# Three stages over the edges of a graph layer become one pass over a ring of gathered groups

## The chip, the cores and the metric

One core of one Trainium2 chip runs the whole program. The metric is the device time of one execution in microseconds (us); the time of a kernel is the median of its runs.

## What is computed

One layer for 6250 nodes with 256 channels and 100000 edges sorted by destination. Only the graph attention matters here; it has 4 heads of 64 channels.

```python
Q, K, V = (enh @ W + b for each of q, k, v)          # per node, 4 heads x 64
mod_k = K[src] + 0.2 * rel[:, None, :]               # per edge
scores = jnp.einsum('ehd,ehd->eh', Q[dst], mod_k) / D ** 0.5
seg_max = jax.ops.segment_max(scores, dst, num_segments=N)
ex = jnp.exp(scores - seg_max[dst])
denom = jax.ops.segment_sum(ex, dst, num_segments=N)
agg = jax.ops.segment_sum((ex / denom[dst])[:, :, None] * V[src], dst, num_segments=N)
```

Beside it stand a linear-attention mixer (keys and values of all nodes give one 64x64 matrix per head, which then acts on every node) and a mixture of 8 experts after a gelu layer.

## The kernel before

The program is a row of stages; between two of them all engines meet. PE is the matmul engine, DVE the vector engine, ACT the scalar engine, POOL GpSimd, SP the engine that only issues transfers.

- `stage_project` normalises the nodes and makes Q (kept in SBUF as three bf16 parts, `q3`), K and V (written to HBM as `kv_d`, 2 KB a node).
- `stage_tiles` cuts the sorted edges into tiles of 128 edges, each belonging to one block of 128 destination nodes. 832 tile places in 104 rows of 8. A second table (`items`) pairs the tiles of a block for the weighted sums.
- `stage_scores` runs over 208 groups of 4 tiles. POOL gathers the source rows of K and V, one indirect DMA of 128 rows a tile (L721), into a ring of 8 groups. PE makes the relation term from a one-hot of the edge's type (L858) and the query term from a one-hot of the destination (L867), 12 matmuls each a group. DVE adds, multiplies and reduces (L771, L776, L781) and makes the one-hots (L730, L732). ACT stores the V half of each group back to HBM in edge order (`v_d`) and keeps the scores in SBUF. Four groups carry one step of the mixer (L743, L820, L824). A gather of an even group waits until the q products of four groups before are done.
- `stage_softmax` turns all scores so that edges lie along rows, scans for the segment maxima forwards and backwards, subtracts, takes the exponential and turns them back. It also folds the mixer into one matrix `z` (L1045) and makes the mixer's products of six of the 13 node quads (L994).
- `stage_aggregate` runs over 440 items of two tiles. SP loads V by item, POOL (L1275) and ACT (L1248) multiply it by the weights, DVE makes a one-hot of the destination (L1309), PE multiplies both (L1362), DVE adds the result to `sums` (L1333). Four PSUM banks hold results.
- `stage_nodes` divides by the denominators, applies the output projection and the mixer's products of the other quads (L1780), and starts the experts; `stage_tail` runs the experts.

Each engine's instructions run in program order. What sets the order inside the three edge stages is the order of the code and semaphores between engines.

Of the kernel before, what the change touches and what calls it, by code (L numbers as in the profile page):

```python
# [34 lines left out]
TS_ROWS = 104  # L35
TS_COLS = 8
T = TS_ROWS * TS_COLS
ITEMS = 440
IT_ROWS = 110
IT_COLS = ITEMS // IT_ROWS  # L40
# [5 lines left out]

# [19 lines left out]

# [279 lines left out]
def stage_tiles(nc, A, M, R):  # L346

    with ExitStack() as ctx:  # L350
# [22 lines left out]
        blk_i = sb("t_blk_i", [TS_ROWS, TS_COLS], I32)  # L373
# [10 lines left out]
        pairs = sb("t_pairs", [P, RBLK])  # L384
        first_item = sb("t_first_item", [P, RBLK + 1])
        item_off = sb("t_item_off", [P, RBLK])
        item_delta = sb("t_item_delta", [P, RBLK])
        item_no = sb("t_item_no", [IT_ROWS, IT_COLS])
        item_begun = sb("t_item_begun", [IT_ROWS, IT_COLS, RBLK])
        item_skip = sb("t_item_skip", [IT_ROWS, IT_COLS, RBLK])  # L390
        item_blk = sb("t_item_blk", [IT_ROWS, IT_COLS])
        item_base = sb("t_item_base", [IT_ROWS, IT_COLS])
        item_tile = sb("t_item_tile", [IT_ROWS, IT_COLS])
        item_i = sb("t_item_i", [IT_ROWS, 2, IT_COLS], I32)
        total_ps = ctx.enter_context(nc.psum_tensor("t_total_ps", [P, RBLK], F32))
        turn_ps = [ctx.enter_context(nc.psum_tensor(f"t_turn_ps{b}", [P, 4, P], F32)) for b in range(4)]
        names = "counted totals number_set placed stored steps turned back table_in src_set dst_set type_set local_set local_stored seg_set cleared items_set"
# [7 lines left out]
        def _(sp):  # L405

            sp.wait_ge(S["placed"], 1)
            sp.dma_start(R["blk"].rearrange("(p k) -> p k", p=TS_ROWS), blk_i[:]).then_inc(S["stored"], 16)
            sp.wait_ge(S["stored"], 16)
            sp.dma_start(M["blk"][:], R["blk"].rearrange("(a n) -> a n", a=1)).then_inc(S["table_in"], 16)  # L410

            sp.wait_ge(S["items_set"], 2)
            sp.dma_start(R["items"].rearrange("k (p c) -> p k c", p=IT_ROWS), item_i[:]).then_inc(S["table_in"], 16)

            for name, tile, ready in (("type", type_b, "type_set"), ("local", local_b, "local_stored")):
                sp.wait_ge(S[ready], 1)
# [18 lines left out]
        def _(dve):  # L435
            st = Steps(dve, S["steps"])

            def then(ins):
# [9 lines left out]
            then(nc.vector.tensor_scalar(room_i[:], room[:], float(P - 1), None, ALU.add))  # L448
            then(nc.vector.tensor_scalar(room_i[:], room_i[:], 7, None, ALU.arith_shift_right))
            then(nc.vector.tensor_scalar(tiles[:], room_i[:], 1.0, None, ALU.max))  # L450
# [6 lines left out]
            dve.wait_ge(S["number_set"], 2)  # L457
# [9 lines left out]
            nc.vector.tensor_copy(blk_i[:], blk[:]).then_inc(S["placed"], 1)  # L467
            nc.vector.tensor_scalar(start_i[:], start[:], float(E), None, ALU.min).then_inc(S["placed"], 1)

            then(nc.vector.tensor_scalar(room_i[:], tiles[:], 1.0, None, ALU.add))  # L470
            then(nc.vector.tensor_scalar(room_i[:], room_i[:], 1, None, ALU.arith_shift_right))
            st.mark(nc.vector.memset(first_item[:, 0:1], 0.0))
            then(nc.vector.tensor_copy(pairs[:], room_i[:]))
            then(nc.vector.tensor_tensor_scan(first_item[:, 1:], M["ones"][:, 0:RBLK], pairs[:], 0.0, ALU.mult, ALU.add))
            then(nc.vector.scalar_tensor_tensor(out=item_off[:], in0=first_item[:, 0:RBLK], scalar=-2.0,
                                                in1=first_tile[:, 0:RBLK], op0=ALU.mult, op1=ALU.add))
# [397 lines left out]
NQ = NBLK // QUAD  # L874


MIXED = range(3, 9)


def full(q):  # L880
# [1388 lines left out]
```

## Time and profile before

| | us |
|---|---|
| median of 3 runs (lowest, highest) | 2430.98 (2426.83, 2432.63) |
| profiled execution, first to last instruction | 2688.0 |
| of it project, tiles | 166.4, 28.2 |
| scores, softmax, weighted sums | 1335.4, 50.5, 423.5 |
| nodes, tail | 374.0, 310.0 |

The profiled execution has no time of its own beside its span, which is 257 us longer than the median of the runs. An engine's busy time is what its instructions took; idle time before an instruction is given with what ended it ("remote" is a semaphore whose sender the profile doesn't name, "issue" a time in which nothing that the profile shows was waited for). DVE's instructions overlap a little, so a row of them is shorter than the sum of its parts.

### The profile page before, as it was taken

The page shows a single profiled execution, that of the slowest core. Times are in us where ns is not written, and L with a number is a line of the kernel's source. Part 1 is how long each engine was busy: PE and PEld are TensorE (multiplying, and loading weights), DVE is VectorE, ACT ScalarE, POOL GpSimd, SP SyncE. Part 2 cuts the span into 40 slices and gives each one's busy share as a digit, 9 for nine tenths or more (in the row PEclk, how much of TensorE's full clock was granted, in tenths as well). Part 3 has the DMA queues.
Part 4 walks back from the last instruction along what each step waited for, and adds up shares of the span by engine and source line. Part 5 has one row for each costly group of instructions (what it writes and reads, how often), then busy time and mean ns, then how long its engine had stood idle before and what let it go on. Part 6 is the DMA issues. An engine that isn't in the chain of part 4 may idle for free. (4 is left out here: it accounts for less than half of the span.)

```text
span 2688.0 us, 50400 instructions
## 1 busy us (share of the span) xinstructions
PE 2053.3 (76%) x11356; PEld 1424.0 (53%) x11357; DVE 1812.8 (67%) x3157; ACT 866.2 (32%) x2796; POOL 1455.5 (54%) x1358
## 2 busy tenths in 40 slices
PE   8945666666666666665666679999987999969997
PEld 4523443443443344343344457777775556558886
DVE  6864677777777777777777878788878787441121
ACT  4530111101101111111111267777763555542221
POOL 4646556666566566566566237777766444113432
PEclk9976777777777777777777889999999999989999
DMA  6648888888888888888889958888864463375441
GB/s 217 224 149 258 272 283 285 282 295 285 287 286 289 288 284 289 287 283 289 291 281 288 248 206 291 280 280 276 281 216 136 143 224 132 120 275 181 167 159 61
DMA packets 388110, 649.78 MB, mean 242 GB/s; under 512 B 40234, under 2 KB 235950, under 8 KB 387924
## 3 DMA queue, kind: packets, MB, share of 16 engines
q1 hardware_dynamic: 200132, 277.43, 31.4%
q0 software_dynamic: 77824, 262.55, 31.1%
q10 hardware_dynamic: 110096, 109.07, 11.6%
q8 instruction: 32, 0.52, 0.1%
q14 instruction: 26, 0.21, 0.0%
HBM read 471.00 MB, written 178.83 MB: 242 GB/s over the span
## 5 line engine op out<-in xcount | busy, mean ns | idle before, releaser
L721 POOL DMA_INDIRECT s_kv<-kv_d,s_index x832 | 792.6, 953 | 528.7 <-issue 230.3
L867 PE MATMUL s_q_ps<-q,s_is_dst 128*128 x2496 | 426.5, 319 | 240.8 <-issue 217.0
L867 PEld LDWEIGHTS s_q_ps<-q,s_is_dst 128*128 128x128 bf16 x2496 | 262.0, 110 | 350.8 <-issue 279.0
L1362 PE MATMUL a_sum_ps<-a_w,a_is_dst 128*128 128x260 f32 x1760 | 403.1, 387 | 20.6 <-DVE sums L1333 11.9
L771 DVE TENSOR_TENSOR s_key<-s_kv,s_rel_ps 128x1024 f32<-128x1024 f32 x208 | 252.6, 1214 | 241.3 <-remote 233.4
L1275 POOL TENSOR_TENSOR a_w<-a_v,a_w 128x512 f32<-128x512 f32 x220 | 299.3, 1366 | 165.9 <-ACT a_w L1232 107.1
L1362 PEld LDWEIGHTS a_sum_ps<-a_w,a_is_dst 128*128 128x128 f32 x1760 | 328.0, 191 | 95.7 <-issue 25.1
L776 DVE TENSOR_TENSOR s_key<-s_key,s_q_ps 128x1024 f32<-128x1024 f32 x208 | 253.9, 1221 | 95.5 <-remote 76.2
L671 ACT COPY scores<-s_part 128x32 f32 (+1 forms) x104 | 22.6, 218 | 864.0 <-DVE s_part L781 716.2
L1248 ACT ACTIVATE a_w<-a_v,a_w 128x64 f32<-128x64 f32 x1100 | 285.7, 335 | 3.6 <-DMA a_v<-v_d 3.6
L1309 DVE SCALAR_TENSOR_TENSOR a_is_dst<-node_of,first_node,a_col_ps 128x256 f32<-128x256 f32 x440 | 208.6, 475 | 82.7 <-PE a_sum_ps L1362 64.9
L781 DVE TENSOR_REDUCE s_part<-s_key 128x16 f32<-128x1024 f32 x208 | 253.7, 1220 | 10.7
L820 PE MATMUL s_mv_ps<-s_mixed 128*128 128x128 f32 x416 | 107.9, 441 | 184.4 <-issue 121.0
L2140 PE MATMUL e_y_ps<-wd,e_ht 128*128 x896 | 204.1, 382 | 10.7 <-ACT e_ht L2001 10.7
L820 PEld LDWEIGHTS s_mv_ps<-s_mixed 128*128 128x128 f32 x416 | 92.6, 327 | 211.0 <-issue 138.0
L858 PEld LDWEIGHTS s_rel_ps<-rel,s_is_kind 64*128 64x128 bf16 x2496 | 103.0, 103 | 167.7 <-issue 167.2
L1333 DVE TENSOR_TENSOR sums<-sums,a_sum_ps 128x260 f32 x440 | 183.2, 416 | 7.5 <-PE a_sum_ps L1362 6.9
L1795 PE MATMUL h_h_ps<-n_x2t,h_w 128*128 128x512 f32 (+1 forms) x416 | 187.2, 573 | 0.2 <-ACT h_ht L1559 0.2
L2140 PEld LDWEIGHTS e_y_ps<-wd,e_ht 128*128 128x128 f32 x896 | 166.7, 191 | 34.3 <-issue 13.7
L858 PE MATMUL s_rel_ps<-rel,s_is_kind 64*128 64x64 bf16 x2496 | 135.5, 203 | 54.3 <-issue 51.2
L2093 DVE TENSOR_TENSOR e_y<-e_y_ps,bd 128x256 f32<-128x256 f32 x56 | 23.6, 421 | 217.9 <-PE e_y_ps L2140 126.6
L1953 POOL DMA_INDIRECT e_xh<-xh_d,near x56 | 53.5, 955 | 139.4 <-DVE e_res L2097 101.3
(308 smaller groups left out, 2879.8 us busy)
## 6 DMA issues: line engine op xcount, KB each, us to landing
a_v<-v_d SPq DMA_DIRECT2D x440, 256.0 KB, 3.7
v_d<-s_kv ACTq DMA_DIRECT2D x208, 512.0 KB
s_local<-local_d SPq DMA_DIRECT2D x106, 256.0 KB
xh_d<-h_hid SPq DMA_DIRECT2D x24, 1024.0 KB, 7.5
s_kind<-type_d SPq DMA_DIRECT2D x212, 64.0 KB
s_kv<-kv_d,s_index POOLq DMA_INDIRECT x832
kv_d<-pkv SPq DMA_DIRECT2D x50, 256.0 KB, 2.0
wd<-in_L_ffn_Wd SPq DMA_DIRECT2D x8, 1024.0 KB, 11.9
```

What stands on the lines that cost most here:

```text
L721: nc.gpsimd.indirect_dma_start(out=kv[:, g * GROUP + b, :], out_offset=None, in_=R["kv"], in_offset=bass.IndirectOffsetOnAxis(ap=index[:, ...
L771: nc.vector.tensor_tensor(by_head(key[:, b]), by_head(kv[:, g * GROUP:(g + 1) * GROUP, 0:C]), rel_ps[b][:, 0:GROUP, None, :].broadcast_to( ...
L776: nc.vector.tensor_tensor(key[:, b], key[:, b], q_ps[b][:], ALU.mult).then_inc(S["qr_free"], 1)
L781: nc.vector.tensor_reduce(part[:, h, b * GROUP:(b + 1) * GROUP, :].rearrange("p u h -> p (u h)"), key[:, b].rearrange("p u (h d) -> p (u h ...
L820: ins = nc.tensor.matmul(mv_ps[:, pair], mvs[:, pair], mks[:, pair], start=True, stop=True)
L858: ins = nc.tensor.matmul(rel_ps[b][:, u, :], is_kind[half, h, u * P:(u + 1) * P], M["rel3"][half, j, :], start=(j == 0), stop=(j == 2))
L867: ins = nc.tensor.matmul(q_ps[b][:, u, :], is_dst[:, h, e], M["q3"][:, bass.ds(regs[g % GROUPS * GROUP + u], 1), j, :] .rearrange("p a c - ...
L1248: ins = nc.scalar.activation(w[:, g % WRING, u, at], v[:, g, u, at], ACT.Copy, scale=w[:, g % WRING, u, C + hd:C + hd + 1])
L1275: nc.gpsimd.tensor_tensor(heads(w[:, at, mine, 0:C]), heads(v[:, g, mine, :]), w[:, at, mine, C:, None].broadcast_to([P, len(tiles), H, D] ...
L1309: nc.vector.scalar_tensor_tensor(out=is_dst[:, g % WRING, 2 * k:2 * k + 2, :], in0=node_of[:, bass.ds(tile[j], 2)][:, :, None].broadcast_t ...
L1362: ins = nc.tensor.matmul(sum_ps[(g * PAIRS + k) % BANKS][:], is_dst[:, g % WRING, 2 * k + u, :], w[:, g % WRING, 2 * k + u, :], start=(u = ...
L2140: ins = nc.tensor.matmul(y_ps[n % 2][:, b, :], ht[:, n % 2, c, b * P:(b + 1) * P], wd[:, bass.ds(regs[b], 1), c, :].rearrange("p a n -> p ...
```

## The change

`stage_scores`, `stage_softmax` and `stage_aggregate` become `stage_edges`, and a short `stage_join` folds the mixer. A block of nodes now gets a whole number of tile pairs, so there are 880 tile places: 220 groups of 4, in 55 chunks of 16 tiles. The loop has 20 steps a turn, one group a step. In step s POOL gathers group s+3 and weighs group s-5, DVE makes the scores of group s, PE sums group s-6. The gathered V stays in a ring of ten groups and is weighed in place; nothing is stored and loaded again. After each chunk, PE turns its scores, DVE scans them, and a chain on POOL carries the maximum of a segment that crosses tiles; a node block that reaches into the next chunk has its sums multiplied by a factor for the new maximum. The sums use one PSUM bank, and a group's two halves follow each other. The mixer's small steps move from DVE to POOL. `stage_tiles` drops the item table and writes masks for the scans to HBM. `stage_nodes` makes the mixer's products of all quads (`MIXED = range(0, 0)`).

```diff
-TS_ROWS = 104
+TS_ROWS = 110
...
+            nc.vector.tensor_scalar(mask[:], mask[:], -1.0, BIG, ALU.add, ALU.mult).then_inc(S["masks_ready"], 1)
...
+RG = 10
+CHUNK_T = 16
+NGROUP = T // 4
+BODY = 20
...
+LAG = 6
...
+        ACT_TILES = {g: range(0, 2 if g % 4 in (0, 2) else 1) for g in range(BODY)}
+        POOL_TILES = {g: range(ACT_TILES[g].stop, GROUP) for g in range(BODY)}
...
-                    pool.wait_ge(S["index_ready"], i * RING + g + 1)
-                    pool.wait_ge(v_out[g], i * 16)
-                    pool.wait_ge(S["key_added"], i * RING + g + 1)
-                    if g % 2 == 0:
-                        pool.wait_ge(S["qr_done"], i * RING + g + 4)
...
+            def gather(s, i):
+                g = s % RG
+                since(pool, "index_ready", i * BODY + s + 1)
+                since(pool, "summed", 2 * (i * BODY + s - RG) + 2)
...
+            def weigh(s, i):
+                b = s - 5
+                since(pool, "ex_ready", 2 * (i * 5 + b // 4 + 1))
...
+                nc.gpsimd.tensor_tensor(by_head(kv[:, mine, C:]), by_head(kv[:, mine, C:]),
+                                        kv[:, mine, C - H:C, None].broadcast_to([P, len(tiles), H, D]), ALU.mult
+                                        ).then_inc(S["pool_done"], 1)
...
+            def add(a, k, i):
+                n = (i * BODY + a) * 2 + k
+                since(dve, "summed", n + 1)
+                since(dve, "added", n)
...
+                nc.vector.scalar_tensor_tensor(out=at, in0=at, scalar=M["keep"][:, bass.ds(n, 1)], in1=sum_ps[:, 0:AGG],
+                                               op0=ALU.mult, op1=ALU.add).then_inc(S["added"], 1)
...
+                nc.vector.tensor_tensor(hot[:, b % 2], M["col"][:, None, :].broadcast_to([P, GROUP, P]),
+                                        M["place"][:, bass.ds(n * GROUP, GROUP), None].broadcast_to([P, GROUP, P]),
+                                        ALU.is_equal).then_inc(S["hot_done"], 1)
...
+            def aggregate(a, k, i):
...
+                since(pe, "added", 2 * n + k)
...
-MIXED = range(3, 9)
+MIXED = range(0, 0)
```

POOL in the scores loop before: gathers only (`s_kv` is the ring, `s_index` the source nodes).

```order
L721 DMA s_kv<-kv_d,s_index 128x512 x4
L714 REGISTER_ALU
L721 DMA s_kv<-kv_d,s_index 128x512 x4
L714 REGISTER_ALU
L718 REGISTER_ALU
L721 DMA s_kv<-kv_d,s_index 128x512 x8
```

POOL in the new loop, the last step of a chunk and the first of the next (`s_carry`, `s_drop`, `s_run_f`, `s_run_b`, `s_ends` belong to the chain of maxima, `s_rr`, `s_vkv`, `s_mixed` to the mixer).

```order
L823 TENSOR_TENSOR s_kv<-s_kv 128x2x256 [waits s_ex_ready]
L857 TENSOR_SCALAR s_rr<-s_ss 128x16 [waits s_ss_ready,s_rkv_ready]
L860 TENSOR_TENSOR s_vkv<-s_rr 128x8 [waits s_rr_ready]
L813 DMA s_kv<-kv_d,s_index 128x512 [waits s_index_ready,s_summed]
L813 DMA s_kv<-kv_d,s_index 128x512 x3
L823 TENSOR_TENSOR s_kv<-s_kv 128x3x256 [waits s_ex_ready]
L833 TENSOR_TENSOR s_carry<-s_run_f,s_record 1x64 [waits s_ends_run,s_chain_back]
L835 TENSOR_TENSOR s_carry<-s_run_b,s_record 1x64
L836 TENSOR_TENSOR s_drop<-s_run_f,s_run_b 1x4
L838 COPY s_ends<-s_run_f 1x4
L841 TENSOR_SCALAR s_drop<-s_drop,s_record 1x4 [waits s_chained]
L866 TENSOR_TENSOR s_mixed<-s_mixed,s_rkv 128x512 [waits s_rkv_ready]
```

What moved: the weighing of the later stage, the chain and three mixer operations now stand between POOL's gathers.

DVE in the scores loop before, one group with the mixer's addition into `dots`.

```order
L771 TENSOR_TENSOR s_key<-s_kv,s_rel_ps 128x1024
L774 REGISTER_ALU
L776 TENSOR_TENSOR s_key<-s_key,s_q_ps 128x1024
L780 REGISTER_ALU
L781 TENSOR_REDUCE s_part<-s_key 128x16
L738 TENSOR_TENSOR dots<-dots,s_mv_ps 128x512
```

DVE in the new loop, the second step of a chunk (the output named `q` is `sums`, which lies in the memory of `q3`; `s_turn_ps` is the PSUM bank of the small transposes, `s_hot` the node one-hot).

```order
L980 SCALAR_TENSOR_TENSOR q<-q,keep,s_sum_ps 128x260
L904 TENSOR_TENSOR s_kv<-s_kv,s_q_ps 128x4x256
L1013 TENSOR_TENSOR dots<-dots,s_mix_ps 128x512
L912 TENSOR_REDUCE s_part<-s_kv 128x4x4
L947 SCALAR_TENSOR_TENSOR s_most<-s_mask,s_turn_ps,s_most 64x128
L951 SCALAR_TENSOR_TENSOR s_most<-s_mask,s_turn_ps,s_most 64x128
L955 TENSOR_TENSOR s_score<-s_turn_ps,s_most 64x128
L988 TENSOR_TENSOR s_hot<-col,place 128x512
L980 ISA
L980 SCALAR_TENSOR_TENSOR q<-q,keep,s_sum_ps 128x260
L885 TENSOR_SCALAR s_is_dst<-s_local,lane 128x1024
L887 TENSOR_SCALAR s_is_kind<-s_kind,lane 128x512
```

What moved: additions, node one-hots and the shift of the scores stand between the products of the scores.

## Rows read from the trace of the kernel before

**Rows 1.** Busy time by stage: project, tiles, scores, softmax, weighted sums, nodes, tail.
```profile
core 0: us, PE busy (x) PEld busy (x) DVE busy (x) ACT busy (x) POOL busy (x), PEclk, DMA share, GB/s
0.00:166.40 166.40, 152.94 (x510) 81.55 (x511) 123.69 (x369) 82.76 (x205) 90.24 (x112) 1.00 0.66 219
166.40:194.60 28.20, 3.93 (x18) 3.16 (x18) 20.59 (x56) 5.48 (x5) 8.79 (x10) 0.50 0.27 62
194.60:1530.00 1335.40, 844.34 (x5828) 534.97 (x5828) 971.38 (x1149) 153.87 (x520) 792.56 (x832) 0.75 0.89 282
1530.00:1580.50 50.50, 39.14 (x190) 32.41 (x190) 44.17 (x57) 33.56 (x40) 2.81 (x4) 0.89 0.53 182
1580.50:2004.00 423.50, 403.13 (x1760) 327.99 (x1760) 332.72 (x882) 327.06 (x1540) 299.28 (x220) 0.99 0.82 273
2004.00:2378.00 374.00, 347.14 (x1606) 211.87 (x1606) 248.65 (x474) 190.32 (x323) 151.99 (x66) 0.97 0.45 155
2378.00:2688.00 310.00, 262.66 (x1444) 232.10 (x1444) 71.56 (x170) 73.16 (x163) 109.79 (x114) 0.94 0.48 170
```

**Rows 2.** Groups on POOL: count, busy us, mean ns, idle before and its ends.
```profile
L721 POOL DMA_INDIRECT s_kv<-kv_d,s_index x832 | 792.6, 953 | 528.7 <-issue 230.3 <-remote 215.1 <-PE s_q_ps L867 65.4
L1275 POOL TENSOR_TENSOR a_w<-a_v,a_w 128x768 f32<-128x768 f32 x165 | 241.9, 1474 | 77.4 <-ACT a_w L1232 71.9 <-DMA a_v<-v_d 2.5
L1275 POOL TENSOR_TENSOR a_w<-a_v,a_w 128x512 f32<-128x512 f32 x55 | 57.4, 1044 | 88.5 <-DMA a_v<-v_d 53.3 <-ACT a_w L1232 35.2
...
L256 POOL TENSOR_TENSOR pqr<-pqf,q 128x512 f32<-128x512 f32 x25 | 29.0, 1159 | 3.8 <-POOL q L253 2.9
...
L424 POOL IOTA t_number<- 104x8 f32 x1 | 0.1, 138 | 1.2 <-POOLq L69 1.2
```

**Rows 3.** Timeline in scores, PE and POOL: start, us, what, idle before.
```profile
913.64 0.37 PE L867 MATMUL s_q_ps<-q,s_is_dst 128*128 x1 [1.82 <-issue]
...
915.33 0.95 POOL L721 DMA_INDIRECT s_kv<-kv_d,s_index  x1 [2.75 <-remote]
916.58 0.95 POOL L721 DMA_INDIRECT s_kv<-kv_d,s_index  x1 [0.31 <-issue]
```

**Rows 4.** Timeline at the end of scores: the last gather and the last instruction.
```profile
1503.23 0.95 POOL L721 DMA_INDIRECT s_kv<-kv_d,s_index  x1 [0.30 <-issue]
...
1529.34 0.22 ACT L671 COPY scores<-s_part 128x32 f32<-128x32 f32 x1 [9.61 <-DVE s_part L781]
```

**Rows 5.** Timeline in scores, DVE: two groups without a wait.
```profile
901.99 1.22 DVE L771 TENSOR_TENSOR s_key<-s_kv,s_rel_ps 128x1024 f32<-128x1024 f32 x1 [3.06 <-remote]
...
906.35 1.20 DVE L771 TENSOR_TENSOR s_key<-s_kv,s_rel_ps 128x1024 f32<-128x1024 f32 x1
...
909.98 1.21 DVE L743 TENSOR_REDUCE s_ss<-s_mixed 128x16 f32<-128x1024 f32 x1
```

**Rows 6.** Timeline in weighted sums, DVE: an addition and the one-hot after it.
```profile
1703.63 0.41 DVE L1333 TENSOR_TENSOR sums<-sums,a_sum_ps 128x260 f32 x1
1703.96 0.47 DVE L1309 SCALAR_TENSOR_TENSOR a_is_dst<-node_of,first_node,a_col_ps 128x256 f32<-128x256 f32 x1
```

**Rows 7.** Groups on DVE near to its new operations.
```profile
L738 DVE TENSOR_TENSOR dots<-dots,s_mv_ps 128x512 f32<-128x512 f32 x52 | 35.2, 677 | 0.4 <-remote 0.4
...
L1103 DVE TENSOR_TENSOR_SCAN m_most<-m_new,m_score 104x1024 f32<-104x1024 f32 x4 | 9.1, 2284 | 0.0
...
L1124 DVE TENSOR_TENSOR_SCAN m_run_f<-m_gate_f,m_ends_t 4x104 f32<-4x104 f32 x1 | 0.4, 361 | 0.0
```

**Rows 8.** Groups on DVE in softmax: a compare and a mask pass of 1024 columns.
```profile
L1094 DVE TENSOR_TENSOR m_new<-segment 104x1023 f32<-104x1023 f32 x1 | 1.2, 1225 | 0.0
L1095 DVE TENSOR_SCALAR m_new<-m_new 104x1025 f32<-104x1025 f32 x1 | 0.8, 773 | 0.0
```

**Rows 9.** Timeline in softmax, which starts at 1530.0: the mixer's matrix `z`.
```profile
1542.07 0.60 ACT L1045 ACTIVATE z<-x_z_ps 128x512 f32<-128x512 f32 x1
```

**Rows 10.** Group on PE in nodes: the mixer's products of 25 blocks.
```profile
L1780 PE MATMUL n_swap_ps<-z,n_xnt 128*128 128x256 f32 x100 | 22.7, 379 | 0.0
```

More of the change, by code:

```diff
@@ L580, in stage_scores @@
         is_kind = sb("s_is_kind", [P, 2, GROUP * P], BF16)
-        key = sb("s_key", [P, 2, GROUP, C])
-        part = sb("s_part", [P, RING // 2, HALF, H])
+        hot = sb("s_hot", [P, 2, GROUP, P])
+        part = sb("s_part", [P, H, CHUNK_T])
+        R64 = H * CHUNK_T
+        mask = sb("s_mask", [R64, MLEN])
+        record = sb("s_record", [1, RECORD])
+        ahead = sb("s_ahead", [R64, P])
+        most = sb("s_most", [R64, P])
+        score = sb("s_score", [R64, P])
+        ends = sb("s_ends", [1, H, CS])
@@ L598, in stage_scores @@
[L598 to L602 removed]
+        q_ps = [ps(f"s_q_ps{b}", [P, GROUP, C]) for b in range(2)]
+        rel_ps = ps("s_rel_ps", [P, 2 * GROUP, D])
+        mix_ps = ps("s_mix_ps", [P, MI])
@@ L608, in _, with steps_of, has, mixing @@
+        def steps_of(last):
+            return range(BODY + LAG + 2 if last else BODY)
+        def has(s, off, first, last):
+            return not (first and s + off < 0) and not (last and s + off >= BODY)
+        def mixing(s, off, first, last):
+            return not (first and s + off < 0) and not (last and s + off >= 0)
         @block.sync
         def _(sp):
-            def rows_of(h, n):
-                sp.dma_start(local[:, h, :], row(R["local"], n)).then_inc(rows_in[h], 16)
+            def rows_of(pair, n):
+                h = pair % 2
+                sp.dma_start(local[:, h, :], R["local"][bass.ds(n, 1), :].broadcast_to([P, 2 * GROUP * P])
+                             ).then_inc(rows_in[h], 16)
@@ new lines, in body @@
+            def body(i, first, last):
+                for s in steps_of(last):
+                    if has(s, 4, first, last):
+                        indices(s + 4, i, first)
+                    if s % 4 == 1 and has(s, -2, first, last):
+                        exponentials(s, i)
+                    if has(s, -5, first, last):
+                        weigh(s, i)
+                    mixer(s, i, first, last)
+            for g in range(4):
+                indices(g, 0, True)
+            turns(act, body)
@@ new lines, in _, with before, looped @@
+            st.mark(nc.vector.tensor_copy(at(LN, CHUNK_T)[:, :, 0:CHUNK_T - 1], tall(link[:, 1:], CHUNK_T - 1)))
+            st.settle()
+            nc.vector.memset(both[:, 0:1], 0.0).then_inc(S["records_ready"], 1)
+            def before():
+                held["blk"] = [dve.snap(r, min_val=0, max_val=RBLK - 1) for r in blk_at]
+            def looped(i, first, last):
+                if not first:
+                    before()
+                body(i, first, last)
+            turns(dve, looped)
@@ L811, in _ @@
+            dve.wait_ge(S["added"], 2 * NGROUP)
         @block.tensor
         def _(pe):
[L813 to L821 removed]
@@ new lines, in _, with looped @@
+            relations(0, 0, 0)
+            queries(0, 0, 0, GROUP)
+            relations(0, 0, 1)
+            pe.wait_ge(S["straddle_in"], 1)
+            nc.tensor.matmul(turn_ps[:, 0:NCHUNK], M["ones"][0:1, :], first_row[:], start=True, stop=True).then_inc(S["straddle_in"], 1)
+            def looped(i, first, last):
+                if not first:
+                    held["blk"] = [pe.snap(r, min_val=0, max_val=RBLK - 1) for r in at_block]
+                body(i, first, last)
+            turns(pe, looped)
@@ L1371 @@
+            act.wait_ge(S["z_read"], 1)
 LANES = 32
```

1262 lines of the change are left out of this document (590 added, 672 removed).

## The prediction

> **What bounds the kernel now.** I read the busy time by stage first. Three stages are what the change replaces: scores (1335.4 us), softmax (50.5) and weighted sums (423.5); the other four keep their work [rows 1]. In the weighted sums PE is the bound: 403.1 of 423.5 us busy at a granted clock of 0.99 [rows 1]. In scores no engine is full: DVE 971 us, PE 844, POOL 793 of 1335 [rows 1]. The timeline says why POOL is nearer to its limit than it looks: a gather (128 rows of 2 KB) takes 0.95 us and the next starts 0.30 us later, so the pitch is 1.25 us and a group of four costs 5.0 us [rows 2, 3]. The 832 gathers thus fill 1040 us of the stage; POOL's remaining gaps are waits of some 2.7 us, and just ahead of them PE crawls through single matmuls, with up to 1.8 us of idle that no other engine ends [rows 3]. A gather waits for the q products of four groups earlier, so PE's crawl holds POOL.
>
> **The trace is 257 us longer than the runs** (2688.0 against a median of 2431.0). I ask which stage could be that much shorter. Weighted sums, nodes and tail hold PE busy for 403 of 424, 347 of 374 and 263 of 310 us [rows 1]; scores alone has room. Without PE's crawl POOL's pitch would set it: 1040 us, plus 26 us from the last gather (1503.2) to the stage's end (1529.6) [rows 4], makes 1066; 1335 less 257 is 1078. The two agree, so I count scores at 1078 us in an unprofiled run, bound by POOL, and the three replaced stages at 1078 + 50.5 + 423.5 = 1552 us. Predicted is the unprofiled median; a profile of the changed kernel may again be longer.
>
> **The change, part by part.** The new loop has 220 groups of 4 tiles (880 tiles, against 832, as each block now gets whole pairs), in 55 chunks of 4 groups. It takes away the store of the values, their reload, the softmax stage, and the separate sums. But nothing leaves POOL or DVE for another engine: POOL's gathers and POOL's weighing, which were in two stages, now stand in one queue, and so do DVE's key products and its additions. I sum each queue for one chunk.
>
> *POOL*: 16 gathers x 1.25 = 20.0 us [rows 2, 3]. Weighing: two groups of 3 tiles at 1.474 and two of 2 tiles at 1.044, 5.04 us [rows 2] (before, one group in four had 2 tiles, now one in two: ScalarE takes more). Seven small operations (the chain of maxima, two for the mixer): between 0.14 us, the smallest POOL row, and 1.16, a 128x512 product; I take 0.25, as they have 4 to 64 columns on one partition or 8 to 16 on 128: 1.75. The mixer's 128x512 product, moved here from DVE: 1.16 [rows 2]. Sum 28.0 us. No row shows what follows a gather if it isn't a gather: its 0.30 us gap may be hidden by the product, which would take off 4 x 0.30 and leave 26.8; I keep the gap, as every gap after a gather in the loop has it.
>
> *DVE*: the key sum, product, reduction and one-hots of two groups run from 901.99 to 909.98, 7.99 us, so 16.0 per chunk [rows 5]. Eight additions at the pitch of 0.33 us that they have beside their neighbours, 2.7 [rows 6]. Four compares of 128x512 for the node one-hots: nearest is a 128x512 sum, 0.68 alone, about 0.6 in a row, 2.4 [rows 7]. Two scans of 128 columns: from 0.36 us for 104 columns and 2.28 for 1024, 0.4 each, 0.8 [rows 7]. Small steps at the chunk's ends 0.7; the three 64x128 shifts 0.8; rescaling 4 and 256 columns 0.55 (a 260-column addition takes 0.42 [rows 6]); loading eight block numbers 0.5, of which there is no row (0 to 1.2). Mixer: two 128x512 reductions, the sum into dots, a reciprocal, 1.95 [rows 7]. Together 26.4 us. Then the order: the two halves of a group's sum share one PSUM bank, so the second half's matmuls start when DVE has added the first. After steps 0 and 2 of a chunk DVE's next instruction but a short one is that second addition, and it must sit through 4 matmuls (403.13 / 1760 = 0.23 us each [rows 1], 0.92) and two hand-overs, 1.1 and 0.6 us. DVE: 28.1 us.
>
> *PE*: 844.3 / 208 = 4.06 us a group for scores and mixer, 403.1 / 220 = 1.83 for the sums [rows 1], 23.6 a chunk, with transposes some 25.
>
> So POOL (28.0) and DVE (28.1) are both full and wait for each other: chain for DVE's scans, shift for the chain, weighing for the exponentials, gathers for sums that DVE has freed. I take 28.8 us a chunk, the larger sum and 2%: 55 x 28.8 = 1584 us. With the drain of the old loop and one gather ahead (26 + 1 us [rows 4]) the stage is 1611.
>
> *Around it.* The tiles stage loses the item table, which lay beside the edge gathers, and gains at its end three compares of 1024 columns (1.23 us each [rows 8]), a pass over 3080 columns (2.3, three times 0.77 [rows 8]) and a 1.4 MB store that is waited for (about 5): +11. A stage that folds the mixer stays from softmax; there z was ready 12.7 us after its start [rows 9], so 14. Nodes now makes the mixer products of six row groups that softmax had made: 24 blocks x 22.7 / 25 = 22 us on PE [rows 10], which is busy 93% there [rows 1]: +22. DMA loses the 0.5 MB store per group and the reload; its share was 0.89 in scores [rows 1], so gathers land no later than now.
>
> Sum: 1611 + 11 + 14 + 22 = 1658 against 1552, +106 us: **2537 us**, 4.4% slower. The break-even is (1552 - 27 - 47) / 55 = 26.9 us a chunk; each 1 us per chunk moves the time by 55 us.
>
> A rule against the change: before, the matmul sums, the column numbers and the products that DVE read beside POOL's weighing came from PSUM, and POOL's 3-tile product took 1.474 us [rows 2]. Now the node one-hots, the shifts and the rescaling read two operands from SBUF. The Trainium skill (SBUF — State Buffer, Who interferes with whom) says that such an operation and a GpSimd operation that reads SBUF shut each other out for a whole instruction. No row here shows it. By the rows I leave it at nothing; by the rule it is the third rival.
>
> **Rivals.**
> 1. *Faster*: the 0.30 us between gathers is not POOL's own, or is hidden. Then POOL needs at most 26.8 us and down to 16 x 0.95 + 8 = 23, and DVE decides, without the waits of the second halves if PE is ahead: 26.4 x 55 = 1452, total 2405. It decides below 26.9 us a chunk. For it: the gap is the same 0.30 everywhere, as a queue's would be. Against: 832 x 1.25 fits the unprofiled scores stage, and the waits are built into the order.
> 2. *PE's order*: at the scores stage's clock of 0.75 [rows 1] the sums cost 1.83 x 0.99 / 0.75 = 2.42 us a group and PE 27 us a chunk with transposes; it also waits for eight additions, some 0.5 us each, with the next q products queued behind: 31 us, 2658. For it: PE now has three jobs in one queue. Against: the clock was 0.96 and more where PE was busier [rows 1].
> 3. *The lock*: one compare per weighing waits or makes POOL wait, 4 x 0.68 = 2.7 us a chunk: 31.5 us, 2685.
>
> **How the numbers follow.** Forecast (27.2 to 30 us a chunk) 0.55, rival 2 0.14, rival 3 0.08, rival 1 0.17, no change 0.06. A measurement of this kernel tells about 0.3% from no change. Faster is rival 1; slower is the forecast with rivals 2 and 3, 0.77. The range reaches from just inside rival 1 (26.6 us a chunk, 2416) to rivals 2 and 3 (2680), and leaves out about 0.2. The forecast's own range is 2450 to 2605.
>
> **What would show it.** In the new loop: a gather pitch of 1.25 us and POOL busy or issuing in over 95% of a 28 to 29 us chunk; DVE idle under 2 us a chunk, ended by PE's sum matmuls; DMA share well under 0.89; z some 14 us after the loop; nodes some 20 us longer. I am wrong if a gather after a product starts without the 0.30 us gap, if PE crawls in the unprofiled runs too, or if the chunk is ended by a chain from scores to weights that neither queue's sum contains.

## The result: 16% slower, and the loop runs at no engine's pace

| | us |
|---|---|
| before, median (lowest, highest) | 2430.8 (2426.8, 2432.6) |
| after, median (lowest, highest) | 2831.2 (2824.4, 2832.8) |
| after / before, 95% interval | 1.164, 1.162 to 1.166 |
| predicted | 2537, range 2416 to 2680 |

The profiled execution of the changed kernel has a span of 2822.6 us, so this time the profile and the runs agree, and stages can be compared with the sum that the prediction made. Busy time by stage; the columns are those of [rows 1], the rows are tiles, the new loop, join, nodes:

```profile
169.20:209.50 40.30, 5.92 (x20) 3.78 (x20) 22.93 (x51) 9.60 (x7) 9.71 (x9) 0.50 0.28 79
209.50:2103.00 1893.50, 1402.26 (x8282) 939.67 (x8282) 1417.29 (x2309) 627.29 (x2065) 1293.90 (x1525) 0.82 0.55 152
2103.00:2118.50 15.50, 7.33 (x24) 5.45 (x24) 0.00 (x0) 1.61 (x2) 1.31 (x3) 0.70 0.60 187
2118.50:2514.20 395.70, 370.34 (x1702) 231.10 (x1702) 240.68 (x474) 196.89 (x335) 152.31 (x66) 0.97 0.44 147
```

Against [rows 1], tiles took 12.1 us more (forecast 11), join 15.5 (14), nodes 21.7 more (22). The miss is in one number: the loop took 1893.5 us where 1611 stood in the sum; without the 27 us of its ends that is 33.9 a chunk against 28.8. In it no engine is full: PE is busy 74%, DVE 75%, POOL 68%. The stretch from 300 to 2000 us (columns as above; 802 gathers, so 50.1 chunks), and two groups of POOL in it (columns as in [rows 2]):

```profile
300.00:2000.00 1700.00, 1278.00 (x7592) 859.22 (x7590) 1291.22 (x2096) 587.99 (x1916) 1182.36 (x1397) 0.83 0.55 155
```

```profile
L813 POOL DMA_INDIRECT s_kv<-kv_d,s_index x802 | 800.9, 999 | 306.7 <-issue 212.3 <-PE s_sum_ps L1142 52.9 <-ACT s_index L739 41.5
...
L823 POOL TENSOR_TENSOR s_kv<-s_kv 128x768 f32<-128x768 f32 x201 | 254.9, 1268 | 185.0 <-ACT s_kv L757 182.3
```

POOL's busy time there is 1182.4 us (23.6 a chunk), and the gaps of its gathers add 4.2: 27.8, where the forecast had 28.0. DVE's is 1291.2, 25.8 a chunk (forecast 26.4 before waits). So both queues' sums were right, and 6 us a chunk of waits stand on top. The largest waits of PE, DVE and POOL for another engine in the same stretch (engine and line <- who ended the wait: us in all, times, longest):

```profile
PE s_sum_ps L1142 <- DVE q L980: 218.6, 173, 4.4
DVE q L980 <- PE s_sum_ps L1142: 212.5, 195, 2.5
...
POOL s_kv L823 <- ACT s_kv L757: 182.3, 49, 4.6
...
PE s_turn_ps L1174 <- ACT s_factor L749: 123.8, 50, 2.6
DVE dots L1013 <- PE s_mix_ps L1199: 86.2, 48, 2.7
```

Two stories can be read there. PE and DVE wait for each other at the one PSUM bank of the sums: 4.4 and 4.2 us a chunk. And POOL waits 3.6 us a chunk for exponentials, once in each chunk. The timeline of one chunk shows what these come from (start, us, what, [idle before]):

```profile
1000.62 0.30 POOL L833 TENSOR_TENSOR s_carry<-s_run_f,s_record 1x64 f32<-1x64 f32 x1
...
1001.66 0.31 POOL L841 TENSOR_SCALAR s_drop<-s_drop,s_record 1x4 f32<-1x4 f32 x1 [0.18 <-POOL s_ends L838]
...
1003.13 2.05 PE L1199 MATMUL s_mix_ps<-s_mixed 128*128 128x128 f32 x8 [0.64 <-POOL s_mixed L866]
...
1004.97 1.49 PE L1126 MATMUL s_q_ps<-q,s_is_dst 128*128 x6
...
1006.25 1.12 PE L1142 MATMUL s_sum_ps<-s_kv,s_hot 128*128 128x260 f32 x4
...
1007.30 0.22 PE L1166 MATMUL s_turn_ps<-ident,s_carry 1*64 1x1 f32 x2
...
1007.89 0.35 DVE L947 SCALAR_TENSOR_TENSOR s_most<-s_mask,s_turn_ps,s_most 64x128 f32<-64x128 f32 x1 [0.86 <-PE s_turn_ps L1167]
...
1009.16 1.28 ACT L747 ACT_TABLE_LOAD   x1 [14.03 <-DVE s_score L955]
...
1011.01 0.25 PE L1174 MATMUL s_turn_ps<-ident,s_score 64*128 64x64 f32 x1 [2.51 <-ACT s_factor L749]
...
1011.77 1.04 POOL L823 TENSOR_TENSOR s_kv<-s_kv 128x512 f32<-128x512 f32 x1 [3.81 <-ACT s_kv L757]
```

POOL has the chunk's carry ready at 1001.97. PE turns it 5.3 us later, because the mixer's product, q products and a group's sums stand before it in PE's queue. Shift, a table load, exponential and the turn back follow, and at 1011.77, 9.8 us after the carry, POOL can weigh. Between the two POOL had one product and four gathers to do, and idled 3.81 us. PE meanwhile stood 2.51 us at the turn back, with sums, mixer and the next q products behind it.

### The profile page after: what moved, and what is told of

It is laid out like the page before. It is cut to its first block and busy times, and to the rows that moved or that the text cites. A ratio compares the mean times of both kernels' runs of the same rounds, so it can differ in the third digit from the quotient of the medians.

```text
span 2822.6 us, 47713 instructions
## 1 busy us (share of the span) xinstructions
PE 2202.1 (78%) x11982; PEld 1494.6 (53%) x11983; DVE 1876.2 (66%) x3373; ACT 992.2 (35%) x2776; POOL 1657.3 (59%) x1829
## 3 DMA queue, kind: packets, MB, share of 16 engines
q0 software_dynamic: 81792, 275.21, 33.9%
## 5 line engine op out<-in xcount | busy, mean ns | idle before, releaser
L1142 PE MATMUL s_sum_ps<-s_kv,s_hot 128*128 128x260 f32 x1760 | 567.4, 452 | 257.2 <-DVE q L980 251.7
L1142 PEld LDWEIGHTS s_sum_ps<-s_kv,s_hot 128*128 128x128 f32 x1760 | 348.7, 220 | 352.5 <-issue 304.2
L823 POOL TENSOR_TENSOR s_kv<-s_kv 128x512 f32<-128x512 f32 x220 | 279.1, 1270 | 204.7 <-ACT s_kv L757 201.8
L980 DVE SCALAR_TENSOR_TENSOR q<-q,keep,s_sum_ps 128x260 f32 x440 | 211.2, 480 | 254.6 <-PE s_sum_ps L1142 249.6
L769 ACT ACTIVATE s_kv<-s_kv 128x64 f32<-128x64 f32 x1320 | 336.6, 337 | 5.1
L912 DVE TENSOR_REDUCE s_part<-s_kv 128x16 f32<-128x1024 f32 x220 | 268.4, 1220 | 16.8
L896 DVE TENSOR_TENSOR s_kv<-s_kv,s_rel_ps 128x1024 f32<-128x1024 f32 x220 | 257.8, 1212 | 25.5 <-issue 25.5
L904 DVE TENSOR_TENSOR s_kv<-s_kv,s_q_ps 128x1024 f32<-128x1024 f32 x220 | 265.4, 1206 | 0.8
L1177 PE MATMUL s_mix_ps<-wmix,s_xnt 128*128 128x512 f32 x400 | 244.4, 743 | 0.0
L2049 DVE TENSOR_TENSOR e_y<-e_y_ps,bd 128x256 f32<-128x256 f32 x56 | 23.6, 421 | 216.7 <-PE e_y_ps L2096 216.7
L988 DVE TENSOR_TENSOR s_hot<-col,place 128x512 f32<-128x512 f32 x220 | 149.3, 679 | 0.0
## 6 DMA issues: line engine op xcount, KB each, us to landing
wd<-in_L_ffn_Wd SPq DMA_DIRECT2D x8, 1024.0 KB, 12.1
```

The costliest lines, as they stand in the source:

```text
L769: ins = nc.scalar.activation(at, at, ACT.Copy, scale=kv[:, slots.start + u, C - H + hd:C - H + hd + 1])
L823: nc.gpsimd.tensor_tensor(by_head(kv[:, mine, C:]), by_head(kv[:, mine, C:]), kv[:, mine, C - H:C, None].broadcast_to([P, len(tiles), H, D ...
L896: nc.vector.tensor_tensor(by_head(mine), by_head(mine), rel, ALU.add).then_inc(S["key_added"], 1)
L904: nc.vector.tensor_tensor(mine, mine, q_ps[s % 2][:], ALU.mult).then_inc(S["mul_done"], 1)
L912: nc.vector.tensor_reduce(part[:].rearrange("p h t -> p t h")[:, t0:t0 + GROUP, :], by_head(kv[:, tile_range(s), 0:C]), AX_X, ALU.add).the ...
L980: nc.vector.scalar_tensor_tensor(out=at, in0=at, scalar=M["keep"][:, bass.ds(n, 1)], in1=sum_ps[:, 0:AGG], op0=ALU.mult, op1=ALU.add).then ...
```

## The experiments

Each is an edit of the changed kernel (2831 us) unless it says otherwise. Times are medians; the ratio is to the kernel before, with its 95% interval.

**Was the forecast's start right?** One run on the kernel before, as the prediction counted its scores stage at 1078 us where the trace had 1335.

```diff
+                    for b in range(6):
+                        nc.gpsimd.memset(idle[:, b * 16:(b + 1) * 16], 0.0).then_inc(S["idled"], 1)
+                    pool.wait_ge(S["idled"], (i * RING + g) * 6 + 6)
```

> The kernel before with six small stores to memory by POOL after each group of gathers, and a wait for the last. The prediction held the scores loop to be bound by POOL's gathers in a run without profile (5.0 of 5.2 us a group). If so, six stores of 0.15 to 0.25 us, less a gap of 0.30 that they may hide, cost 0.6 to 1.2 us a group, 208 groups: +125 to +250 us, 2555 to 2680. If PE, DVE or the transfers bind it, up to 2450.

2659.5 us (1.094, 1.092 to 1.096): +229 us, or 1.10 a group. In the timeline of its POOL a group takes 6.0 us. Between a group's last gather and the next one lie 1.25 us where a gap of 0.30 had been: six stores of 0.33 us in all, and the wait for the last of them. (The row names DVE's key sum for that wait, but this had ended 0.6 us before; in other groups the same wait is put down to the stores, to another engine or to none.)

```profile
706.28 0.94 POOL L722 DMA_INDIRECT s_kv<-kv_d,s_index  x1 [0.30 <-issue]
707.21 0.33 POOL L726 MEMSET s_idle<- 1x16 f32 x6
708.47 0.95 POOL L722 DMA_INDIRECT s_kv<-kv_d,s_index  x1 [0.92 <-DVE s_key L776]
```

The profile of this run is as long as its runs (2659.2), and its scores stage goes from 196.7 to 1497.5 us, 1301. Less 229 that is 1072 for the kernel before: scores was bound by POOL, and the base of the forecast's sum holds.

**One suspect at a time.** A second PSUM bank for the sums (q products in a ring of three one-bank halves); no table loads in the loop; one more step between scores and weights; less weighing on POOL.

```diff
-        q_ps = [ps(f"s_q_ps{b}", [P, GROUP, C]) for b in range(2)]
-        sum_ps = ps("s_sum_ps", [P, 512])
+        q_ps = [ps(f"s_q_ps{b}", [P, 2, C]) for b in range(3)]
+        sum_ps = [ps(f"s_sum_ps{b}", [P, 512]) for b in range(2)]
...
-                since(pe, "added", 2 * n + k)
+                since(pe, "added", 2 * n + k - 1)
```

> The changed kernel with a second PSUM bank for the sums: the q products go into a ring of three one-bank halves, and the bank that this frees takes the second half of each group's sum, so PE need not wait for DVE's first addition. Changed kernel: 2831 us, 34.3 us a chunk. Theory 1, the handing over of one bank: DVE waits 212.5 us in 1700 us for PE's sums (4.3 us a chunk) and PE 218.6 for DVE's additions (4.4); with two banks most of both goes, 3.5 to 4.3 us a chunk: 2595 to 2640. Theory 2, the chain from scores over exponentials to weights: these waits are only where its lateness shows, and they move elsewhere: 2770 to 2831. Theory 3, POOL's queue is full: 2831.

2839.7 us (1.171, 1.166 to 1.175): nothing gained. The waits of PE for additions are gone from the list and those of DVE for sums fell to 116.3, yet the other story's waits grew:

```profile
POOL s_kv L826 <- ACT s_kv L760: 210.3, 48, 4.9
...
DVE dots L1018 <- PE s_mix_ps L1204: 121.4, 48, 4.6
...
DVE q L985 <- PE s_sum_ps L1147: 116.3, 164, 1.3
```

```diff
-                    nc.scalar.activation(skv[:], vkv[:], ACT.Sqrt).then_inc(S["skv_ready"], 1)
+                    nc.scalar.activation(skv[:], vkv[:], ACT.Copy).then_inc(S["skv_ready"], 1)
```

> The mixer's square root on ScalarE becomes a copy (so the mixer's values are wrong), which removes both table loads of 1.28 us in a chunk. Theory 2: the load ahead of the exponential lies in the chain, 55 x 1.28 = 70 us: 2760. Theory 1: PE stands 1.28 us less behind the exponentials, of which some is taken back at the next addition: 2790 to 2831. Theory 3: 2831.

2887.0 us (1.188, 1.186 to 1.191): slower by 56, against every theory. The kernel leaves out the mixer's root, so it is a probe and no candidate.

```diff
-LAG = 6
+LAG = 7
...
-                        gather(s + 3, i)
+                        gather(s + 2, i)
...
-                b = s - 5
+                b = s - 6
```

> One more step between scores and weights: group s-6 is weighed and s-7 summed in step s (s-5 and s-6 before), the turned exponentials come at the end of PE's step, and the gathers run two groups ahead in place of three. Theory 2: POOL's 182.3 us of waits for exponentials in 1700 (3.7 us a chunk) and PE's 123.8 (2.5) go; they lie beside each other, so 2.5 to 3.7 us a chunk: 2630 to 2690. Theory 1: PE no longer stands behind the exponentials but still behind the additions: 1 to 2 us a chunk, 2720 to 2780. Theory 3: 2831, or slower, as gathers have a step less to land.

2965.3 us (1.221, 1.217 to 1.225): slower by 134, though POOL no longer waits for exponentials at all. Here something new shows. The same DVE instructions take longer, in groups of the changed kernel:

```profile
L887 DVE TENSOR_SCALAR s_is_kind<-s_kind,lane 128x512 bf16<-128x512 bf16 x100 | 34.6, 346 | 0.0
...
L947 DVE SCALAR_TENSOR_TENSOR s_most<-s_mask,s_turn_ps,s_most 64x128 f32<-64x128 f32 x50 | 17.4, 348 | 48.4 <-PE s_turn_ps L1167 48.4
```

and of the run with the lag:

```profile
L887 DVE TENSOR_SCALAR s_is_kind<-s_kind,lane 128x512 bf16<-128x512 bf16 x94 | 115.4, 1227 | 0.0
L947 DVE SCALAR_TENSOR_TENSOR s_most<-s_mask,s_turn_ps,s_most 64x128 f32<-64x128 f32 x47 | 73.6, 1566 | 30.9 <-PE s_turn_ps L1167 30.9
L938 DVE TENSOR_TENSOR_SCAN s_run_f<-s_record,s_ends 1x68 f32<-1x68 f32 x47 | 53.1, 1131 | 0.0
```

Its timeline shows beside what: a one-hot of 0.35 us that starts ahead of POOL's product ends when the product has ended.

```profile
445.06 0.95 POOL L813 DMA_INDIRECT s_kv<-kv_d,s_index  x1 [0.30 <-issue]
...
445.44 2.23 DVE L887 TENSOR_SCALAR s_is_kind<-s_kind,lane 128x512 bf16<-128x512 bf16 x1
446.03 1.48 POOL L823 TENSOR_TENSOR s_kv<-s_kv 128x768 f32<-128x768 f32 x1
```

Such instructions have two inputs in SBUF (scan, shift, node one-hot) or bf16 data (the one-hots); the key products and sums, whose second input is in PSUM, and the reductions never stretch. Over 1700 us the excess is some 190 us, 4 a chunk. In the changed kernel itself it is 6 us in all, as its order keeps the two apart.

```diff
-        ACT_TILES = {g: range(0, 2 if g % 4 in (0, 2) else 1) for g in range(BODY)}
+        ACT_TILES = {g: range(0, 3) for g in range(BODY)}
```

> ScalarE weighs three tiles of each group and POOL one (before, ScalarE two or one). Theory 3: POOL's products of 1.04 and 1.48 us become four of some 0.6, 2.6 us a chunk less: 2690. Theory 1: 2820 to 2840. Theory 2: ScalarE's three tiles take 12 instructions of 0.26 us, 3.1 us after the exponentials where POOL's 3 tiles took 1.48, so the first sum of each chunk comes 1 to 1.6 us later: 2860 to 2915.

2795.8 us (1.151, 1.149 to 1.153): POOL's products took 2.1 us a chunk less (254.9 us in 50.1 chunks became 152.4 in 51.3), the time fell by 0.6 a chunk.

**POOL's products away.** ScalarE weighs every tile, POOL none; then with the lag, with lag and bank, and with the bank alone.

```diff
-        ACT_TILES = {g: range(0, 2 if g % 4 in (0, 2) else 1) for g in range(BODY)}
+        ACT_TILES = {g: range(0, GROUP) for g in range(BODY)}
...
-                    if has(s, -5, first, last):
-                        weigh(s, i)
```

> The changed kernel with ScalarE weighing all four tiles of a group, and POOL none. Theory 3 (POOL's queue is full): 5 us a chunk less on POOL, 2600 or less. Theory 4 (DVE's instructions with two inputs in SBUF, or with bf16 data, stand still while a POOL product has the memory; this is what took the gain of the other edits away): the changed kernel itself loses only some 6 us to this in 1700, as its order keeps the two apart, so this edit alone gives little: 2770 to 2840, the four tiles taking 4.1 us on ScalarE where POOL's three took 1.48 beside one or two on ScalarE.

2787.5 us (1.147, 1.144 to 1.150).

> One more step between scores and weights (2965 us by itself), with all weighing on ScalarE as in the run beside it. Theory 4: without POOL's products nothing holds DVE's instructions, some 190 us of stretched ones go in 1700, and the step bought by the lag counts: 2600 to 2700. If the lag is slow for another reason (gathers two groups ahead, waits for additions), it stays 100 us or more above the run beside it: 2880 to 2970.

2813.3 us (1.159, 1.156 to 1.163), between its two expectations. The lag costs 26 us here, and cost 134 with products on POOL: the 108 between go with the products, and no stretched instruction is left in its trace. But the lag gives nothing either. DVE's key sums now stand idle 151 us in 1700 with no engine named for it; they also wait for gathered rows, whose transfers start a step later, so that is the likely reason.

> The same with the second PSUM bank for the sums. Theory 4 with theory 1: the bank's handing over, some 2 to 4 us a chunk between PE and DVE, goes now that nothing takes it back; the product in two halves costs 0.6 us a chunk: 2480 to 2600. If the bank never mattered: as the run with the lag, plus 0 to 30 us.

2679.4 us (1.101, 1.099 to 1.103): with the lag the second bank is worth 134, though 2600 at most was expected.

> The second PSUM bank for the sums, with all weighing on ScalarE and without the lag. On POOL's side the bank gave nothing (2840 against 2831), with the lag and ScalarE it gave 134 us. Theory 4 (POOL's products hold DVE's instructions and so take the bank's gain back): 2787 less 100 to 150, 2637 to 2690. If it was the lag that made the bank count: 2760 to 2800.

2782.8 us (1.145, 1.142 to 1.147): without the lag it is worth 5, POOL's products or not. So the theory that those products took the bank's gain back fell. What the lag adds is a step on the way from scores to weights; on that way lies the next part.

**The order.** With second bank and weights on ScalarE, places inside a step change: DVE scans first, then keys; sums and dots later; PE turns the exponentials back behind its second sums.

```diff
+                    if s % 4 == 0 and live(-1):
+                        scans(s, i)
                     if s % 2 == 0 and live(0):
                         add_key(s, i)
                         add_key(s + 1, i)
-                    if live(-7):
-                        add(s - 7, 1, i)
-                    if s % 4 == 0 and live(-1):
-                        scans(s, i)
                     if live(0):
                         multiply(s, i)
...
+                    if live(-6):
+                        aggregate(s - 6, 1, i)
                     if s % 4 == 1 and live(-2):
                         turn_back(s, i)
-                    if live(-6):
-                        aggregate(s - 6, 1, i)
```

> The same, and the order inside a step changed: DVE scans first in a chunk's first step, adds into dots and takes the second half of a sum later; PE turns the exponentials back behind the second half of its sums and no longer ahead of it. Theory 5 (with the lock and the bank out of the way the rest is waits in queues that run in program order): PE's 2.5 us a chunk behind the exponentials and some 3 us a chunk of DVE's waits for dots, carry and sums go, 2 to 4 us a chunk: 2430 to 2560. DVE's own busy time, 26.6 us a chunk, bounds it at 55 x 26.6 + 956 = 2419. If the waits only move: 2600 to 2690.

2681.1 us (1.102, 1.100 to 1.104): 102 less, and a closed loop in view. Its timeline, from one gather that waited for sums to the next:

```profile
1029.48 0.95 POOL L816 DMA_INDIRECT s_kv<-kv_d,s_index  x1 [4.36 <-PE s_sum_ps L1136]
...
1036.12 1.01 POOL L816 DMA_INDIRECT s_kv<-kv_d,s_index  x1 [0.67 <-issue]
...
1040.93 0.30 POOL L826 TENSOR_TENSOR s_carry<-s_run_f,s_record 1x64 f32<-1x64 f32 x1
...
1043.90 2.05 PE L1193 MATMUL s_mix_ps<-s_mixed 128*128 128x128 f32 x8 [2.17 <-POOL s_mixed L857]
...
1048.09 0.22 PE L1160 MATMUL s_turn_ps<-ident,s_carry 1*64 1x1 f32 x2
...
1048.68 0.35 DVE L940 SCALAR_TENSOR_TENSOR s_most<-s_mask,s_turn_ps,s_most 64x128 f32<-64x128 f32 x1 [4.92 <-PE s_turn_ps L1161]
...
1049.95 1.28 ACT L750 ACT_TABLE_LOAD   x1 [8.25 <-DVE s_score L948]
...
1052.44 3.93 ACT L772 ACTIVATE s_kv<-s_kv 128x64 f32<-128x64 f32 x16
...
1056.62 1.12 PE L1136 MATMUL s_sum_ps<-s_kv,s_hot 128*128 128x260 f32 x4 [1.66 <-ACT s_kv L772]
...
1060.69 0.94 POOL L816 DMA_INDIRECT s_kv<-kv_d,s_index  x1 [4.36 <-PE s_sum_ps L1136]
```

31.2 us: gathers that wait for a ring place, POOL's carry queued behind them, the mixer's product ahead of the carry on PE, shift, exponential, weights, sums, ring place. Every step waits for the one before, on four queues, and its length is the chunk.

```diff
+                        nc.gpsimd.tensor_tensor(rkv[:], vkv[:], skv[:], ALU.pow).then_inc(S["rkv_ready"], 1)
```

> The same as the run with the order, and POOL takes the mixer's power of -1/2 in place of ScalarE's root and DVE's reciprocal, so no table is loaded in the loop. If the load ahead of the exponential (1.28 us a chunk) is still in the chain: 30 to 70 us less than the run beside it; if the order has taken it out: within 15 us of it.

2742.0 us (1.128, 1.126 to 1.130): slower by 61. POOL's power is dear:

```profile
L851 POOL TENSOR_TENSOR s_rkv<-s_vkv,s_skv 128x8 f32<-128x8 f32 x48 | 80.5, 1677 | 8.1 <-POOL s_vkv L847 8.1
```

1.68 us more in POOL's part of the loop, and the table load taken out of ScalarE's (PE's wait for the factor fell from 78.4 to 18.3 us in 1700), came to 61 / 55 = 1.1 us more a chunk. Time put on POOL there is not hidden.

**The carry's place.** PE turns it at the end of the chunk's first step, ahead of the mixer's product; in the changed kernel DVE's shift also goes ahead of its addition into `dots`. Then the same in the reordered kernel, and there with the power on POOL.

```diff
-                    if s % 4 == 1 and live(-2):
-                        turn_chain(s, i)
...
+                    if s % 4 == 0 and live(-1):
+                        turn_chain(s, i)
                     mixer(s, i, first, last)
```

> The changed kernel with two instructions' places altered: PE turns the carry of the chunk's maxima at the end of the chunk's first step, ahead of the mixer's dots product (which waits for POOL), and DVE shifts the scores ahead of its addition into dots (before: q products, the dots product and two sums stood before the carry, and the addition before the shift). Theory 6 (one loop sets the time of a chunk: carry, shift, exponentials, weights, sums, then the gathers that wait for their places in the ring, then POOL's next carry behind these gathers): in the chunk at 1000 us POOL's chain ended at 1001.97 and PE turned the carry at 1007.30, DVE shifted at 1007.89; with the new order the shift can come some 2.5 to 4 us sooner, 55 x 2.5 to 4: 2610 to 2700. If DVE's instructions then meet POOL's products (theory 4), part of it is given back: up to 2800. If the waits for additions set the time: 2810 to 2850.

2855.4 us (1.172, 1.169 to 1.175). The waits that it was to remove went (POOL for exponentials 50.6 us in 1650, PE for the factor 6.6), and those at the bank grew:

```profile
DVE q L980 <- PE s_sum_ps L1142: 254.3, 158, 2.5
...
PE s_sum_ps L1142 <- DVE q L980: 349.7, 199, 3.7
```

DVE's instructions also stretch beside POOL's products here, by some 100 us in 1650. The scan of the chain took 0.39 us in the changed kernel:

```profile
L938 DVE TENSOR_TENSOR_SCAN s_run_f<-s_record,s_ends 1x68 f32<-1x68 f32 x48 | 66.3, 1382 | 0.0
```

> The run with the new order (2681 us; second bank, weights on ScalarE), and PE's carry ahead of the dots product. There DVE waits 237 us in 1700 for the carry (4.5 us a chunk): at 1043.75 POOL was done and the carry came at 1048.09. Theory 6: 3.5 to 4.5 us a chunk, 2435 to 2490. If the loop is closed elsewhere: 2600 to 2681.

2603.1 us (1.068, 1.066 to 1.070): 78 less, under half of the expectation.

> The same, and the mixer's power of -1/2 on POOL, so that no table is loaded in the loop. Theory 6: the load of 1.28 us ahead of the exponential is in the loop that sets the time, up to 55 x 1.28 = 70 us less than the run beside it; with the old place of the carry this edit cost 61 us, which would repeat if POOL's queue sets the time.

2672.4 us (1.099, 1.097 to 1.101): the power costs 69 here.

**Both loops at once.** Carry's place and second bank in the changed kernel, nothing else.

> The changed kernel with the carry's new place and the second PSUM bank together, weights still by POOL and ScalarE. Alone the carry cost 24 us and the bank 9. Theory 6 with theory 1: with the carry early, POOL no longer waits for exponentials (50.6 us in 1650 against 180.9), but DVE waits 254 us for sums and PE 350 for additions, 5.3 and 7.3 us a chunk, so the loop over the one bank sets the time, and the second bank now counts: 2.5 to 4.5 us a chunk, 2610 to 2720. If what holds the run with the carry is POOL's products stopping DVE (some 100 us) and nothing else: 2800 to 2860.

2661.9 us (1.096, 1.094 to 1.098). This puts the two together:

| us | one bank | two banks |
|---|---|---|
| carry late | 2831 | 2840 |
| carry early | 2855 | 2662 |

Each edit alone gives nothing; both give 169 us. Two loops, one over the bank between PE and DVE and one over the carry through all queues, are nearly equally long, and each hides the other.

One rival has to be kept apart. Beside POOL's products DVE's instructions stretch in three corners of this table: by some 45 us in 1700 with the bank alone, 100 in 1650 with the carry alone, 50 in 1550 with both, against 6 in 1700 with neither. The table doesn't say how much of the time these cost, and the carry alone was not tried without POOL's weighing. But the four runs with all weights on ScalarE, in which next to nothing stretches, have the same pattern with the lag in the carry's place:

| us | one bank | two banks |
|---|---|---|
| no lag | 2787 | 2783 |
| lag | 2813 | 2679 |

So the pattern of two loops that hide each other stands without the stretching; the 169 us may hold a share of it.

**What is left.** The reordered kernel with carry, gathers two groups ahead, and ScalarE reporting each half of a group; then two more places altered (PE's dots product behind the turned exponentials, the squares' reduction earlier on DVE).

```diff
-                        gather(s + 3, i)
+                        gather(s + 2, i)
...
+                    if u % 2 == 1:
+                        ins.then_inc(S["act_done"], 1)
```

> The run with order and carry (2603 us), with two edits that cut its loop: the gathers run two groups ahead in place of three, so that a gather waits for sums that are a step older, and ScalarE reports each half of a group's weights by itself. In the run before, one loop is closed: gather (1500.85) that waited for a sum, POOL's rows to the carry (1514.1), exponentials turned (1521.0), weights (to 1525.6), sums (to 1530.8), gather (1531.56): 30.7 us. Theory 6: cut, the time falls to what DVE needs, 26.6 us a chunk busy and some waits, 27.0 to 28.5: 2440 to 2525. If the gathers then land too late for DVE, or the loop is closed by PE: 2540 to 2620.

2542.6 us (1.046, 1.044 to 1.048), the fastest version of the new loop, and still slower than before. POOL's waits for sums fell from 322.3 us in 1700 (the run with the order) to 7.9 in 1550, so that loop is cut.

```diff
-                    if s % 4 in (2, 3):
+                    if s % 4 == 2:
                         mixer(s, i, first, last)
...
+                    dots(s, i, first, last)
+                    if live(-6):
+                        aggregate(s - 6, 1, i)
```

> The run with two groups of lead (2543 us) with the next two places altered: PE's dots product goes from ahead of a chunk's second step to behind the turned exponentials, and DVE's reduction of the values' squares goes ahead of the scores' reduction in the fourth step. There DVE waited 77 us in 1550 for sums that stood behind the dots product (1.3 us in the chunk at 1500), and POOL 217 us for the reduction, with its next gathers queued behind (4.1 us in that chunk), while DVE waited 43 us for keys. If these waits are what is left above DVE's own 25.9 us a chunk: 1.5 to 2 us a chunk less, 2435 to 2460, about the kernel before. If DVE then waits for the q products or the loop turns: 2500 to 2543.

2557.4 us (1.051, 1.049 to 1.053): no gain, and above both expectations. The waits that it aimed at fell (DVE for sums 77.4 to 13.4, for keys 42.8 to 9.6), and another took their place:

```profile
DVE dots L1007 <- PE s_mix_ps L1185: 86.8, 48, 2.7
```

## Why the prediction was wrong

- *Base.* "I count scores at 1078 us", bound by POOL: right. The stores put it at 1072.
- *POOL 28.0 us, DVE 26.4, PE some 25*: right. Measured 27.8, 25.8 and 25.5 (PE: 1278.0 / 50.1). Inside POOL's sum two small things were off and cancelled: the gap after a group's last gather is hidden by a product (446.03 follows 445.06 + 0.95 at once in the run with the lag), and gathers took 0.999 us, not 0.953.
- *Around it*: right within 2 us each.
- *"1.7 us" for DVE's second halves*: mis-sized. DVE waited 4.2 us a chunk for sums, at every second addition (195 of 401), as PE's sums stood behind other work of PE.
- *"I take 28.8 us a chunk, the larger sum and 2%"*: the step that failed. It takes the pace of the fullest queue and lets the waits between queues hide in the others' slack. The queues run in program order, and the chunk's carry goes POOL, PE, DVE, ScalarE, PE, ScalarE, POOL and back into POOL's queue; while POOL waits for the end of that way its own 28 us do not run. POOL's chunk is its 27.8 and 5.5 of waits (182.3 + 52.9 + 41.5 us in 50.1 chunks), and small waits make it 33.9. So POOL was busy or issuing in 82% of the chunk, where over 95% was forecast, and DVE idle for 8.1 us, where under 2 was. Loosening the carry's way and the bank together took 169 us off, either alone none. That the carry's way was a loop could be read from the order: the weighing of the chunk's first group stands in the very step in which its shift is made.
- *What would make it wrong*: the prediction named it, a chunk "ended by a chain from scores to weights that neither queue's sum contains". It gave this no price and no chance. Its parts were known from the order: scans, three shifts, an exponential and two turns, each behind what is queued on its engine.
- *Rival 1* (gap hidden, DVE decides) did not happen. *Rival 2* (PE's order) had half of the mechanism, waits for additions with work queued behind, priced at 31 us; alone it is not the cause either, as the second bank gave nothing. The argument against it misread [rows 1]: softmax and tail, where PE was busier than in scores, ran at 0.89 and 0.94, and only the other three at 0.97 and more. The loop's clock was 0.82, and PE needed 25.5 us, not 27. *Rival 3* (the lock) had its mechanism right and its size wrong: in the changed kernel it took 6 us from DVE's instructions, and 65 of POOL's gathers took 25 us more than their median, together under 1 us a chunk where 2.7 was its price; some 190 us on DVE came as soon as one step was moved. The Trainium skill (SBUF — State Buffer, Who interferes with whom) says that a DVE instruction with two SBUF inputs, or in a fast mode that uses both ports, and a GpSimd instruction that reads SBUF exclude each other; the rows of the run with the lag agree, at up to 2.31 us for an instruction of 0.35.

What stays open: why removing the table loads cost 56 us in the changed kernel. Its DVE instructions stretched by some 90 us in 1700 beside POOL's products, which would pay for it; that is read, not tried. How much of the 169 us is the stretching and not the loops was not separated. Nor did any run show that the new loop can reach DVE's 26 us; at 2543 it takes some 29 a chunk, against a break-even of 26.9.

## What to carry to other kernels

When stages are merged into one software pipeline, sum each queue, and then also follow every value that comes back to the queue it started from: the length of that way, with what is queued ahead of it on each engine, is a bound like a full engine. Two such loops of like length hide each other, so that an edit that removes one looks useless; pair edits before dropping one. And an order that looks slack may be what keeps DVE and POOL off each other, as the run with the lag showed.

## What was not expected of the hardware

- The one-hot at 445.44 starts 0.59 us before POOL's product does and would have ended before it (0.35 us), and still ends 0.16 us after the product's end: by these rows the product shuts it out from before its own row starts, while POOL's row is still the gather. All 44 of the 94 one-hots that stretched between 300 and 2000 us show the same (0.57 to 0.60 ahead, 0.15 to 0.17 after). The gather by itself doesn't do it: in the run with the lag and all weights on ScalarE, 48 of these one-hots start beside a gather, and none takes over 0.35 us.
- It goes the other way too. Of the gathers of the changed kernel between 300 and 1850 us, 65 took over 1.2 us, and all 65 lie beside a node one-hot of DVE (two inputs in SBUF); 0.953 us is the median. In the scores loop before, where no such instruction stands beside the gathers, the longest took 1.20. In the run with the order a pair of rows reads:

```profile
1031.94 0.68 DVE L981 TENSOR_TENSOR s_hot<-col,place 128x512 f32<-128x512 f32 x1
1031.99 1.47 POOL L816 DMA_INDIRECT s_kv<-kv_d,s_index  x1 [0.30 <-issue]
```

- An element-wise power of 128x8 on POOL takes 1.68 us, a product of the same shape 0.20.
